# The last four heads of a routed expert layer: through all eight experts with gates, instead of sorted to tiles

### Which function is being tuned?

```python
def mixer(k, v, q, ssm_kernel, D, head_dim):       # 32 heads of 8 channels, 16 batches, 512 positions
    kv = einsum("bhil,bhjl->bijhl", k, v)
    out = causal_convolution(kv, ssm_kernel) + kv * D
    return einsum("bijhl,bhil->bjhl", out, q)

def experts(x, router_w, Wa, Wb):                  # 4096 rows of 512, 8 experts of rank 128, top 2
    combine = shares_of_the_two_chosen(x, router_w)     # [rows, 8], zero but for two
    for e in range(8):
        out += combine[:, e, None] * (x @ Wa[e] @ Wb[e])

x = x + mixer(ctx, ctx, layernorm(x), ...)
x = x + experts(layernorm(x), ...)
```

### What was edited?

The third window goes. Heads 28 to 31 are still normed and routed, but neither scattered nor gathered. For each, TensorE turns the 128 rows (T), multiplies them by all eight inner matrices in four steps (H), VectorE multiplies the 8 x 128 inner columns by the row's gates, which are zero for six experts in eight, TensorE turns the result in two steps (U) and sums the outer products of all eight experts in one bank in four steps (O), and VectorE adds that to the head. These 47 steps stand in the queues from slot 34 on: two a slot between the second window's tiles, then eight a slot behind them. The gathers behind slot 32 use ten buffers in place of eight.

```diff
-WINDOWS = [16, 12, 4]
+WINDOWS = [16, 12]
 NW = len(WINDOWS)
+DENSE = sum(WINDOWS)
+NSQ = DENSE // QUAD
...
-    while j < H:
+    while j < DENSE:
         some = []
-        while j < H and len(some) < (1 if s <= H else 4) and done_slot(window_of_head(j)) < s:
...
+STEPS_ALL = [("T", DENSE, 0)]
+for d in range(DENSE, H):
+    STEPS_ALL += [("H", d, i) for i in range(4)] + [("U", d, 0)] + ([("T", d + 1, 0)] if d + 1 < H else []) + [("U", d, 1)]
+    STEPS_ALL += [("O", d, i) for i in range(4)]
+GATED = H + 2
...
+def plan_all():
+    table, left, s = {}, list(STEPS_ALL), GATED
+    while left:
+        for p in range(8):
+            if left and (s >= SLOTS or p % 4 == 1):
+                table[s, p] = left.pop(0)
+        s += 1
+    return table
+ALL = plan_all()
+END = max(SLOTS, len(GATHER) + 1, max(s for s, p in ALL) + 1)
...
-    return h % GR if h < EARLY else GR + (h - EARLY) % MORE
+    return h % GR if h < EARLY else (h - EARLY) % (GR + MORE)
...
+        wide_mem = wt[:].rearrange("p n c -> p (n c)")
+        hid_all, hidt_all, xn_turned = (wide_mem[:, lo:hi] for lo, hi in ((0, 2 * L), (2 * L, 4 * L), (4 * L, 5 * L)))
...
-                for h in fetched(s - 3):
-                    store(h)
+                for w in [s - 2] if s < SLOTS else [s - 2, s - 1, s] if s == SLOTS else [s]:
+                    for d in ended_all(w):
+                        store_all(d)
+                    for h in fetched(w - 1):
+                        store(h)
...
-                if s % QUAD == 1 and 0 <= (s - 5) // QUAD < NQ:
+                if s % QUAD == 1 and 0 <= (s - 5) // QUAD < NSQ:
...
+            def all_rows_out(d):
+                i = d - DENSE
+                act.wait_ge(s_at, i + 1)
+                if i == 0:
+                    act.wait_ge(s_sum, 2 * SUMS * H)
+                else:
+                    act.wait_ge(s_ah, 2 * i)
+                nc.scalar.copy(xn_turned, y_ps[1][:]).then_inc(s_ae, 1)
+            def all_hidden_turned_out(d, g):
+                i = d - DENSE
+                act.wait_ge(s_au, 2 * i + g + 1)
+                if i == 0:
+                    act.wait_ge(s_sum, 2 * SUMS * H)
+                else:
+                    act.wait_ge(s_ao, i)
+                nc.scalar.copy(hidt_all[:, g * L:(g + 1) * L], (t_ps, m_ps)[g][:]).then_inc(s_aue, 1)
...
                 evacuate(s, 0)
+                evacuate_all(s, 0)
...
+            def turn_all_rows(d):
+                i = d - DENSE
+                pe.wait_ge(s_xn, d + 1)
+                if i == 0:
+                    pe.wait_ge(s_wt, NU * H)
+                else:
+                    pe.wait_ge(s_ahe, 2 * i - 1)
+                for n in range(NB):
+                    turned = pe.matmul(y_ps[1][:, n * P:(n + 1) * P], xn[:, d % XR, n * P:(n + 1) * P], ident, start=(n == 0),
+                                       stop=(n == NB - 1), is_transpose=True, skip_group_check=True)
+                turned.then_inc(s_at, 1)
+            def all_hidden(d, part):
+                i = d - DENSE
+                g, lo = part // 2, 2 * (part % 2)
+                if part == 0:
+                    pe.wait_ge(s_ae, i + 1)
+                elif part == 2 and i == 0:
+                    pe.wait_ge(s_wt, NU * H)
+                elif part == 2:
+                    pe.wait_ge(s_afin, i)
+                for n in range(lo, lo + 2):
+                    product = pe.matmul(y_ps[1 + g][:], xn_turned[:, n * P:(n + 1) * P], wa[:, 4 * g:4 * g + 4, n, :], start=(n == 0),
+                                        stop=(n == NB - 1), skip_group_check=True)
+                if lo:
+                    product.then_inc(s_ah, 1)
+            def turn_all_hidden(d, g):
+                i = d - DENSE
+                pe.wait_ge(s_ahe, 2 * i + g + 1)
+                if i:
+                    pe.wait_ge(s_aue, 2 * i + g - 1)
+                elif g == 0:
+                    pe.wait_ge(s_x2, H)
+                else:
+                    pe.wait_ge(s_rt, STEPS * (NQ - 1) + CHOSEN)
+                for e in range(4):
+                    lo = (4 * g + e) * RANK
+                    turned = pe.matmul((t_ps, m_ps)[g][:, e * P:(e + 1) * P], hid_all[:, lo:lo + RANK], ident, start=(e == 0),
+                                       stop=(e == 3), is_transpose=True, skip_group_check=True)
+                turned.then_inc(s_au, 1)
+            def all_outputs(d, part):
+                i = d - DENSE
+                if part % 2 == 0:
+                    pe.wait_ge(s_aue, 2 * i + part // 2 + 1)
+                if part == 0:
+                    pe.wait_ge(s_ahe, 2 * i + 2)
+                for e in range(2 * part, 2 * part + 2):
+                    product = pe.matmul(y_ps[2][:], hidt_all[:, e * P:(e + 1) * P], wb[:, e, :], start=(e == 0), stop=(e == E - 1),
+                                        skip_group_check=True)
+                if part == 3:
+                    product.then_inc(s_ao, 1)
...
                 experts(s, 1)
+                through_all(s, 1)
...
+                if q >= NSQ:
+                    return
...
+            def gates():
+                first = STEPS * (NQ - 1) + STEPS - 3
+                dve.wait_ge(s_rt, first)
+                dve.wait_ge(s_share, 3 * NQ)
+                for k in range(2):
+                    nc.vector.tensor_tensor(at[:, k], masks_of(NQ - 1)[k], share[:, k, DENSE:H].unsqueeze(2).to_broadcast([P, QUAD, E]), ALU.mult)\
+                        .then_inc(s_gate, 1)
+                dve.wait_ge(s_gate, 2)
+                nc.vector.tensor_tensor(gate[:], at[:, 0], at[:, 1], ALU.add).then_inc(s_gate, 1)
+            def gate_hidden(d, g):
+                i = d - DENSE
+                dve.wait_ge(s_ah, 2 * i + g + 1)
+                if i == 0:
+                    dve.wait_ge(s_gate, 3)
+                    dve.wait_ge(s_sum, 2 * SUMS * H)
+                else:
+                    dve.wait_ge(s_au, 2 * i - 1 + g)
+                nc.vector.tensor_tensor(hid_all[:, g * L:(g + 1) * L].rearrange("p (e n) -> p e n", e=4),
+                                        y_ps[1 + g][:].rearrange("p (e n) -> p e n", e=4),
+                                        gate[:, i, 4 * g:4 * g + 4].unsqueeze(2).to_broadcast([P, 4, RANK]), ALU.mult).then_inc(s_ahe, 1)
+            def add_all(d):
+                dve.wait_ge(s_ao, d - DENSE + 1)
+                nc.vector.tensor_tensor(x[:, d, :], y_ps[2][:], x[:, d, :], ALU.add).then_inc(s_afin, 1)
+            def all_experts(s):
+                for p in range(8):
+                    kind, d, i = ALL.get((s, p), (None, 0, 0))
+                    if kind == "H" and i % 2:
+                        gate_hidden(d, i // 2)
+                    elif kind == "O" and i == 3:
+                        add_all(d)
...
+                if s == GATED:
+                    gates()
+                all_experts(s)
```

More of the change, by code:

```diff
@@ L83, in window_of_head @@
 def window_of_head(h):
-    return max(i for i in range(NW) if FIRST[i] <= h)
+    return NW if h >= DENSE else max(i for i in range(NW) if FIRST[i] <= h)
 def last_head(win):
@@ L138, in gathers @@
     table, s, j = [], 0, 0
-    while j < H:
+    while j < DENSE:
         some = []
-        while j < H and len(some) < (1 if s <= H else 4) and done_slot(window_of_head(j)) < s:
+        while j < DENSE and len(some) < (1 if s <= H else 4) and done_slot(window_of_head(j)) < s:
             some.append(j)
@@ L149, with ended_all @@
 GATHER = gathers()
-END = max(SLOTS, len(GATHER)) + 3
+STEPS_ALL = [("T", DENSE, 0)]
[13 more added lines that the diff above has]
+END = max(SLOTS, len(GATHER) + 1, max(s for s, p in ALL) + 1)
+def ended_all(s):
+    return [ALL[s, p][1] for p in range(8) if (s, p) in ALL and ALL[s, p][0] == "O" and ALL[s, p][2] == 3]
 EARLY = sum(len(some) for some in GATHER[:H + 1])
 def buffer_of(h):
-    return h % GR if h < EARLY else GR + (h - EARLY) % MORE
+    return h % GR if h < EARLY else (h - EARLY) % (GR + MORE)
 def uses_of(h):
@@ L231, in build @@
         masks = sb("masks", [P, 2, max(WINDOWS), E])
-        both = sb("both", [P, QUAD, E])
+        both, gate = sb("both", [P, QUAD, E]), sb("gate", [P, QUAD, E])
         at = sb("at", [P, 2, QUAD, E])
@@ L288, in build @@
         s_got, s_part, s_fin, s_out = sem("slot_parts"), sem("first_share_added"), sem("head_finished"), sem("stored")
+        s_gate = sem("gates")
+        s_at, s_ae, s_ah, s_ahe = sem("all_rows_turned"), sem("all_rows_evacuated"), sem("all_hidden_made"), sem("all_hidden_gated")
+        s_au, s_aue, s_ao, s_afin = sem("all_hidden_turned"), sem("all_hidden_turned_out"), sem("all_outputs_made"), sem("all_finished")
         block = ctx.enter_context(nc.Block())
@@ L374, in store, with store_all @@
                 sp.dma_start(out_t[h], x[:, h, :]).then_inc(s_out, 16)
+            def store_all(d):
+                sp.wait_ge(s_afin, d - DENSE + 1)
+                sp.dma_start(out_t[d], x[:, d, :]).then_inc(s_out, 16)
             load_x(0)
```

(38 more changed lines are left out.)

### What does the profiler show before the change?

One profiled execution on the slowest core, in us unless ns is written; L12 is line 12 of the kernel. 1 busy time (PEld: TensorE's weight loads), 2 busy tenths in 40 slices (PEclk: granted clock), 3 DMA queues, 4 the chain that ended last, 5 costly groups with the idle time before them and its releaser, 6 DMA issues.

```text
span 721.0 us, 11431 instructions
## 1 busy us (share of the span) xinstructions
PE 624.2 (87%) x3321; PEld 483.5 (67%) x3321; DVE 543.9 (75%) x1094; ACT 355.5 (49%) x925; POOL 196.7 (27%) x200
## 2 busy tenths in 40 slices
PE   3898887988988987899999999999899975999950
PEld 2677665766767765677777777777687754667630
DVE  2899998999999999978888888888884425500354
ACT  4465344454444634355566555544344742656630
POOL 1000063035107106100420034001500277500754
PEclk9999999999999999899999999999999997999995
DMA  8356566325326234644564446443663499999998
GB/s 264 101 160 188 148 200 230 108 93 181 114 93 219 84 92 139 227 153 149 183 224 151 137 138 239 138 137 124 219 190 103 164 358 385 378 333 320 354 359 311
DMA packets 95563, 142.20 MB, mean 197 GB/s; under 512 B 8912, under 2 KB 45392, under 8 KB 95504
## 3 DMA queue, kind: packets, MB, share of 16 engines
q1 hardware_dynamic: 84976, 107.50, 45.7%
q0 software_dynamic: 10240, 33.56, 12.4%
q10 hardware_dynamic: 288, 0.41, 0.3%
HBM read 85.79 MB, written 55.66 MB: 196 GB/s over the span
## 4 chain that ended last, share of the span: by engine, by line
PE 44%; DVE 26%; DMA 9%; POOL 9%; issue 7%; SPq 3%; ACT 1%; POOLq 0%; DVEq 0%; ACTq 0%
PE y L700 25%; PE h_ps L766 5%; PE o_ps L785 5%; DVE weighted L935 4%; POOL pair L483 4%; POOL qs L483 4%; DVE weighted L932 4%; PE xg_ps L748 3%; DVE pair L894 2%; DVE qs L901 2%; PE m_ps L724 2%; DVE weighted L921 2%; DMA xg<-sorted_rows 2%; DMA weighted<-in_x_turned_dram 2%; DVE weighted L937 2%
## 5 line engine op out<-in xcount | busy, mean ns | idle before, releaser
L700 PE MATMUL y<-pair,toep 128*128 128x320 f32 (+1 forms) x1280 | 344.3, 413 | 17.5 <-DVE weighted L921 6.6
L700 PEld LDWEIGHTS y<-pair,toep 128*128 128x128 f32 x1280 | 233.4, 192 | 77.1 <-issue 15.4
L442 POOL TENSOR_TENSOR rstd<-ve,minus_half 128x2 f32<-128x2 f32 (+3 forms) x25 | 21.2, 848 | 367.9 <-DVE ve L857 367.7
L766 PEld LDWEIGHTS h_ps<-wa,xg_turned 128*128 128x128 f32 x680 | 86.9, 195 | 42.1 <-issue 42.1
L766 PE MATMUL h_ps<-wa,xg_turned 128*128 x680 | 94.5, 283 | 3.5 <-ACT hidden_turned L591 3.1
L785 PE MATMUL o_ps<-wb,hidden_turned 128*128 x170 | 91.3, 620 | 0.8 <-ACT hidden_turned L591 0.8
L467 POOL DMA_INDIRECT sorted_rows<-xn,slot_of x64 | 81.2, 1269 | 31.7 <-issue 17.1
L921 DVE TENSOR_TENSOR weighted<-y,qs 128x320 f32<-128x320 f32 x128 | 62.1, 485 | 27.9 <-PE y L700 25.8
L1104 DVE SCALAR_TENSOR_TENSOR x<-pair,share,x 128x512 f32<-128x512 f32 x32 | 24.0, 752 | 71.6 <-DMA pair<-outputs,out_of 71.1
L519 ACT COPY weighted<-weighted 128x288 f32<-128x288 f32 x64 | 28.3, 442 | 91.6 <-DVE weighted L921 91.6
L597 ACT COPY yo<-o_ps 128x512 f32<-128x512 f32 x85 | 49.7, 584 | 40.3 <-PE o_ps L785 31.8
(11 more groups left out here) (112 smaller groups left out, 774.6 us busy)
## 6 DMA issues: line engine op xcount, KB each, us to landing
xg<-sorted_rows SPq DMA_DIRECT2D x85, 256.0 KB, 4.3
outputs<-yo SPq DMA_DIRECT2D x85, 256.0 KB, 3.8
c_in<-in_c_t_dram SPq DMA_DIRECT2D x32, 352.0 KB, 4.7
x<-in_x_t_dram SPq DMA_DIRECT2D x32, 256.0 KB, 5.1
weighted<-in_x_turned_dram SPq DMA_DIRECT2D x32, 256.0 KB, 3.2
out_dram<-x SPq DMA_DIRECT2D x32, 256.0 KB, 4.5
toep<-padded_taps SPq DMA_DIRECT2D x31, 256.0 KB, 4.0
sorted_rows<-zeros SPq DMA_DIRECT2D x31, 256.0 KB, 4.4
```

The lines of the kernel that those rows point to most:

```text
L700: product = pe.matmul(y_ps[no % YB][:, 0:hi - lo], toep[:, h % 2, (r - n) * P:(r - n + 1) * P], pair[:, h % 2, n, lo:hi], start=(n == 0), ...
L766: product = pe.matmul(h_ps[:, 0:RANK], xgt[:, n * P:(n + 1) * P], wa_flat[:, bass.ds(offsets[t] + n * RANK, RANK)], start=(n == 0), stop=( ...
```

### What were the times without the change?

| | |
|---|---|
| median of 3 runs | 722.57 us (721.12 to 724.04) |
| the profiled execution, its own time | 722.78 us |
| its span in the profile | 721.0 us |
| busy, share of the span: PE, DVE, ACT, POOL | 87%, 75%, 49%, 27% |
| chain that ended last, by engine | PE 44%, DVE 26%, DMA 9%, POOL 9% |
| DMA over 560 to 721 us | 53.14 MB, mean 330 GB/s |

### Faster or slower?

Change in run time: -1.6%.

The changed kernel takes 711.58 us (median; 710.17 to 712.92) beside 721.98 us for the kernel before: a ratio of 0.984 with a 95% interval of 0.980 to 0.987, so 10.4 us faster. The profiled execution took 711.64 us, with a span of 709.8 us. TensorE is busy 641 us of it in place of 624, DMA moves 127.98 MB in place of 142.20.

What follows compares the result with a forecast made beforehand. Behind 558 us the prediction saw TensorE's tile work and a DMA shared by gathers and loads as the bounds. Tiles and first dense head to 656 us, three heads to 705, last add and store 4: span 709, about 711 us, range 701 to 724.

Steps and rivals of the forecast that it cites:

- the first dense head stands where TensorE waits for loads: Among the second window's tiles: a dense head, 16.5 us with turns and waits, fills TensorE time otherwise spent waiting for loads.
- the idle time of the second window: Between about 558 and 666 us: gathers share the DMA with tile loads, so 25 us or so of TensorE lie idle.
- the scatters' part: Ahead of the first gathers: with the eight scatters gone, the gathers start about 10 us sooner.
- the DMA has some 12 MB less to move: Removing 15 tiles with their loads, stores, scatters and gathers spares the DMA some 12 MB.
- End of the second window's tiles: Start near 564 us, 73 us for tiles, 16 for the first dense head, a few for late loads: 656 us.
- Three dense heads: Behind the second window's tiles: three more heads take 49 us, to 705 us, with that window's gathers hidden beside them.
- 0.44 us for a pass over 512 columns: In each dense head: 32 passes at about 0.44 us, from eight passes over 320 columns in 2.32 us; 14 us in all.
- Adding and storing the last head: At the kernel's end, behind the last dense head: 4 us, giving a span of 709 us.
- The rival forecast: Dense steps fill no idle time; second window ends at 682 us, the whole about 736 us; slower by over 0.5%: 0.13.

### Why the time was foretold and its reason was not

The forecast was 711 us, and the kernel takes 711.6. The reason given for it was wrong in its main step, so the hit is in part luck.

**What makes the gain.** The kernel with a third window clears eight blocks of 256 KB in DRAM for it. These writes are issued by SyncE from 582 to 596 us, among the tile loads of the second window and while the gathers of the first 16 heads run. The change removes them. Put back alone into the changed kernel, with nothing that reads them, they bring it to 722.4 us (0.998 of the kernel before, 0.996 to 1.001); some 50 us later, behind the gathers, they leave it at 712.5 us. Measured so, they are the whole of the 10.4 us: all the rest of the change together (15 tiles and their traffic, scatters and gathers, ten gather buffers in place of eight, against four dense heads) moves the time by nothing that these runs can show. The other way round it was not tried: no run moved the cleared rows of the kernel before to another time, which might have given most of the gain without any dense head.

**Failed: "the first dense head stands where TensorE waits for loads", which was to win back the idle time of the second window.** With all dense steps behind the tiles the kernel takes 712.3 us, the same. The tiles' last outer product then starts at 644.1 us in place of 654.2, so of the 15.2 us that a dense head takes about 5 fill idle time. The idle time was no given of the stretch: most of it came from the cleared rows. TensorE's waits for tile loads in the second window's tiles, 13.5 us before, are 1.4 us after. The idle time was over-sized too: 25 us by the forecast, 14.4 us in the trace of the kernel before over 560 to 660 us. The forecast took all time beyond 2.35 us a tile for idle, but part of it was work at a granted clock of 0.86 and 0.80: three tiles' outer products took 1.9 us there in place of 1.0.

**Without effect: the scatters' part.** The gathers were to start 10 us sooner, as the scatters ahead of them go. They start 15 us sooner (569.5 in place of 584.3 us), and the scatters are 9 us of that. But with eight scatters put back alone the kernel takes 713.8 us, at most 2 us more, and its interval (0.980 to 0.990) holds the changed kernel's ratio. The scatters carry as many bytes as the cleared rows. They are in the gathers' queue, though, and the cleared rows in that of the tile loads. They also come earlier, from 568 to 578 us, before the gathers run. Which of the two spares them no run separates. The Trainium skill, "DMA: Bandwidth & Descriptors", section "Issuing engines are not separate DMA queues", says that all of them interleave on the same 16 DMA engines. The trace agrees (both queues share the engines, 53.5% and 49.4% of them), yet equal bytes did not cost the same.

**Too coarse: "the DMA has some 12 MB less to move".** It has 14.2 MB less. 2.1 MB of them, put back, take the gain away; a sum over the DMA as a whole could not say so.

**The terms of the sum.** End of the second window's tiles: 656 us forecast, 655.3 measured; the terms for tiles and one dense head add up because the waits are gone, not because the head fills them. Three dense heads: 49 us forecast, 45.6 measured, as waits inside a head are almost nil. The forecast's 0.44 us for a pass over 512 columns does not follow from its row, which scaled gives 2.32 / 8 x 512 / 320 = 0.46 us; measured are 16 passes in 7.03 us, 0.44 us each. Adding and storing the last head: 4 us forecast, from no row, and 8.9 measured. The last two errors, 3.4 us too many and 4.9 too few, nearly cancel.

**Where the 8.9 us come from.** In the changed kernel the last adds and stores read:

```profile
700.90 0.69 DVE L1217 TENSOR_TENSOR x<-y,x 128x512 f32<-128x512 f32 x1 [1.82 <-PE y L915]
701.51 2.98 DVE L1293 SCALAR_TENSOR_TENSOR x<-pair,share,x 128x512 f32<-128x512 f32 x4
701.62 0.33 SPq L416 DMA_DIRECT2D out_dram<-x  x1
703.07 4.68 SPq L412 DMA_DIRECT2D out_dram<-x  x4
704.41 2.98 DVE L1293 SCALAR_TENSOR_TENSOR x<-qs,share,x 128x512 f32<-128x512 f32 x4
```

Four heads of the second window, whose last gather was issued at 689.3 us, are added behind the last dense head, because VectorE's queue holds them there. With these adds and stores moved ahead of the last head's, the kernel took 709.2 us, 2.4 us less, at the edge of what these runs can tell. With the dense steps all behind the tiles the last matmul ended 6.9 us later, but the end followed it by 3.2 us: the placement between the tiles does win time on TensorE, and the end of the kernel gives nearly all of it back.

**The rival forecast**, 736 us if the dense steps filled nothing, rested on tile loads that come no sooner. The dense steps do fill little, but the loads do come sooner.

**Left open.** With scatters and cleared rows both back and no dense step between the tiles, the last outer product of the second window started at 656.3 us, and before at 658.6; these 2.3 us have no cause shown. The kernel before also lets SyncE wait until the cleared rows have landed; that wait was not tried by itself. What the form of the writes (pieces of 512 bytes) costs is not settled either: in rows of 2 KB they gave 720.7 us, and the two intervals (0.991 to 0.996, and 0.996 to 1.001) just touch. And no run issued the cleared rows from the gathers' queue at the same time.

### What carries over to other kernels?

When a stretch is short of DMA, ask which queue is short and what stands in it: here 2.1 MB in the queue of the critical loads cost 10 us, while the same bytes some 50 us later, or in the other queue ahead of the rush, cost 2 us at most. Look for writes that only prepare something, and try them where no other queue is busy. And a forecast that hits the time can have the wrong reason: put what was removed back, one thing at a time.

### What did the runs show of the hardware?

- Two queues with work shared the 16 DMA engines about evenly: 53.5% and 49.4% with 1,517 packets in GpSimd's and 2,470 in SyncE's, 52.7% and 53.1% with 1,526 and 5,412. With no gathers in flight SyncE's queue alone used 102.2%.
- In that state an issue itself can take long: a store's issue behind the cleared rows took 6.00 us in place of 0.32, and two tile loads stood 11.4 us apart.
- The clock follows the stalls. In the kernel before, granted clock was 0.86 and 0.80 in the 40 us with the long waits for loads, so partly at 1.2 GHz; in the changed kernel it was 1.00 from 540 to 700 us. In the kernel before, the four matmuls right behind a wait of 5.35 us took 1.11 us, where four such took 0.60 to 0.66 us at 1.00.
